# A two-layer decoder block on one core: the first attention begun inside the last pair of the first stage, with another cyclic order of its steps

## The chip, the cores and the metric

One Trainium2 chip, one of its cores. The metric is the device time of one launch in microseconds (us), here the median of several runs. A profile is one execution, recorded by the hardware profiler. The five engines are TensorE (PE; its weight loads are PEld), VectorE (DVE), ScalarE (ACT), GpSimd (POOL) and SyncE (SP).

## What is computed

Eight sequences (batches) of 128 tokens of width 256, `x`, pass six sublayers, each of the form x = x + f(layernorm(x)). Cut to what matters here:

```python
# 1: gated linear recurrence beside a gated MLP
f = tanh(h @ w_f); g = sigmoid(h @ w_i) * silu(h @ w_v)
state_t = f_t * state_{t-1} + g_t
x = x + silu((h @ w_q) * state) @ w_ro + ((h @ w_up) * silu(h @ w_gate)) @ w_down
# 2: attention with 16 heads of 16 to a context of 128 rows; qdq rounds a row to 8 bits by its maximum
q = qdq(h) @ qdq(wq).T + bq; k, v = split(ctx @ wkv.T + bkv)
x = x + qdq(softmax(q k / 4) v) @ qdq(wp).T + bp
# 3: 32 experts with room for 128 tokens each: the best 4 of 8 groups, then the best 4 experts of a token
scores = sigmoid(h @ gate_w.T); idx, w = route(scores + bias)
pos = place of the token among those that chose the expert (in order of tokens); kept if pos < 128
x = x + sum_k w_k * expert_idx_k(h) + relu2(h @ shared_up.T) @ shared_down.T
# 4, 5, 6: attention (layer 2), a decayed recurrence over the context, an 8-bit linear layer
```

## The kernel before

Everything is written out by hand: each engine has its own instruction list, and semaphores join them (`wait_ge`, `then_inc`). Token tiles are batches of 128. The parts:

- **First stage ("a")**, four pairs of batches. `pe_a_project` forms F, I, V, Q, G, U into PSUM banks 1 to 6 and transposes the next pair ahead of U. `act_a` takes the tanh, `dve_a` the products and the scan, `pe_a_down` the output projection into bank 7, `dve_a_residual` adds it to x. `dve_weights` quantises the attention's weights after pair 1; TensorE transposes them and spreads their scales (lines 1883 and 1889) after the last pair.
- **First attention ("b")**: steps s = 0 to 11 (`LAST` = 12), software pipelined. Step s prepares batch s (normalise on POOL, `dve_b_prep` quantises, TensorE turns it, projects keys and query, turns the query, projects the values), runs the four blocks (four heads each) of batch s-1, forms the output of batch s-2 (`pe_back`, `dve_attended`, quantise) and of s-3 (project, residual, statistics), and turns the normalised h of s-4 for the routing, with its gate product. A block n is scores (line 417, two of the banks 0 to 3), row maximum on VectorE (line 509, into `t_nm`), exp on ScalarE (line 473), turn (line 427, bank 4), copy (line 480), times values (line 439, bank 5). Bank 6 serves the bf16 turns, query, output, h turn and gate; bank 7 the keys, then the turned query, then the values, then the turned output. Each engine runs its list of a step in the order in which `pe_b_step`, `act_b_step`, `dve_b_step` and `pool_b_step` call it.
- **Routing ("c")**, in two halves of four batches: `dve_c_scores`, `dve_c_groups`, `dve_c_choose` (the chosen experts as a 0/1 table `c_oh` and its sum over the four places `c_sel`), `pe_c_pos` (counts by triangular products of `c_sel`), `dve_c_place` (place in the expert, tables `c_tok` and `c_at`, then weights and rows), `pe_c_invert` and `dve_c_slots` (which token fills which slot). Beside it the shared expert: `pe_c_up`, `act_c_shared`, `pe_c_down` into banks 4 to 7, `dve_c_shared`.
- **Experts ("x")**: POOL gathers the slots of an expert (`pool_x_gather`, line 1091), TensorE, ScalarE and VectorE work through the 32 experts; results go to memory and `pool_c_gather` fetches them for `dve_c_combine`. Then the second layer ("d", "e", "f"), which the change leaves alone.

## Time and profile before

| | us |
|---|---|
| median of 3 runs (lowest, highest) | 456.27 (454.34, 456.63) |
| the profiled execution: its time | 451.18 |
| its span, first to last instruction | 449.1 |
| TensorE busy | 348.1 (78%) |
| VectorE busy | 292.4 (65%) |
| ScalarE busy | 214.6 (48%) |
| GpSimd busy | 181.7 (40%) |
| mean granted TensorE clock | 0.855 of full |

Share of busy time is an average over stages with different limits. Times of rows are us from the span's start. L417 is line 417 of the kernel. PEclk is the share of TensorE's full clock that was granted in a stretch.

### The profile page before, as it was taken

What the parts mean: (1) busy time and instruction counts of PE and PEld (TensorE: products, weight loads), DVE (VectorE), ACT (ScalarE), POOL (GpSimd) and SP (SyncE); (2) the same over time, 40 slices, a digit from 0 to 9 for tenths busy, and PEclk for the clock granted to TensorE, in tenths of its full rate; (3) what the DMA queues carried; (4) which work ended last, traced back from release to release, by engine and by line L of the source; (5) the groups of instructions that cost most, each with busy time, mean ns of one, the idle gap of its engine ahead of it and who ended that gap; (6) DMA issues with size and microseconds to landing.
All of it is one profiled execution on the core that took longest, in us unless ns stands there. A gap on an engine that the chain in (4) does not pass through costs nothing.

```text
span 449.1 us, 7176 instructions
## 1 busy us (share of the span) xinstructions
PE 348.1 (78%) x2253; PEld 246.5 (55%) x2253; DVE 292.4 (65%) x744; ACT 214.6 (48%) x627; POOL 181.7 (40%) x255
## 2 busy tenths in 40 slices
PE   2999996888888889889989814998786778875221
PEld 2888884555565555475879703655454555543000
DVE  3556544447777687899435434456879879776893
ACT  1231221477677765324335400576765748654321
POOL 1300004433544411200777447635448435334673
PEclk9999999599999985899989975599988959568555
DMA  7980004100000005001497622211010000000001
GB/s 250 331 325 1 1 0 149 39 1 1 15 12 13 13 13 190 23 12 31 143 300 242 179 88 76 69 38 49 25 47 26 11 13 1 14 12 0 12 14 36
DMA packets 20213, 31.60 MB, mean 70 GB/s; under 512 B 3920, under 2 KB 12496, under 8 KB 20048
## 3 DMA queue, kind: packets, MB, share of 16 engines
q1 hardware_dynamic: 17104, 22.74, 14.6%
q0 software_dynamic: 3072, 8.39, 6.6%
q8 instruction: 19, 0.31, 0.3%
q14 instruction: 18, 0.15, 0.1%
HBM read 24.84 MB, written 6.29 MB: 69 GB/s over the span
## 4 chain that ended last, share of the span: by engine, by line
PE 48%; DVE 27%; issue 9%; POOL 5%; ACT 5%; DMA 5%; SPq 0%; DVEq 0%; ACTq 0%; POOLq 0%
PE scores L417 6%; PE scores L241 5%; PE bank L241 5%; PE bank L427 4%; DVE t_nm L509 3%; PE bank L439 3%; PE scores L839 3%; POOL e_x L1091 2%; DVE ln_st L162 2%; PE bank L253 2%; DMA e_x<-h_dram,c_slot 2%; PE bank L1170 2%; PE scores L902 2%; PE bank L912 2%; DVE x_sb L1079 2%
## 5 line engine op out<-in xcount | busy, mean ns | idle before, releaser
L473 ACT ACTIVATE t_pb<-scores,t_nm 128x128 f32<-128x128 f32 x256 | 73.9, 383 | 51.0 <-DVE t_nm L509 50.8
L509 DVE TENSOR_REDUCE t_nm<-scores 128x4 f32<-128x512 f32 x64 | 44.0, 688 | 43.5 <-PE scores L417 43.2
L170 POOL TENSOR_SCALAR ln_ve<-ln_mv 128x1 f32<-128x1 f32 x48 | 12.9, 268 | 134.7 <-DVE ln_mv L164 134.6
L417 PE MATMUL scores<-t_km,t_qT 32*128 32x256 f32 x256 | 51.1, 479 | 0.1
L427 PE MATMUL bank<-ident,t_pb 128*128 128x128 f32 x256 | 46.3, 311 | 1.8 <-ACT t_pt L480 1.3
L1091 POOL DMA_INDIRECT e_x<-h_dram,c_slot x32 | 30.7, 960 | 33.0 <-DVE c_slot L1065 23.5
L480 ACT COPY t_pt<-bank 128x512 f32<-128x512 f32 x64 | 39.7, 621 | 7.3 <-PE bank L427 7.3
L427 PEld LDWEIGHTS bank<-ident,t_pb 128*128 128x128 f32 x256 | 35.4, 162 | 8.3 <-issue 4.9
L1105 POOL DMA_INDIRECT w<-ye_dram,c_grow x32 | 32.1, 1004 | 18.5 <-DMA ye_dram<-w 10.8
L519 POOL TENSOR_TENSOR t_km<-t_kf,parity 128x256 f32<-128x256 f32 x24 | 15.8, 660 | 49.2 <-ACT t_kf L641 39.5
L439 PE MATMUL bank<-t_pt,t_v 128*32 128x128 f32 x512 | 30.6, 316 | 1.2 <-ACT t_pt L480 1.2
L172 POOL TENSOR_TENSOR ln_rstd<-ln_ve,half_pow 128x1 f32<-128x1 f32 x48 | 28.4, 591 | 4.0
L417 PEld LDWEIGHTS scores<-t_km,t_qT 32*128 32x128 f32 x256 | 21.8, 208 | 14.1 <-issue 9.2
L241 PE MATMUL scores<-scratch,w 128*128 128x256 f32 x96 | 24.4, 417 | 0.8 <-ACT scratch L261 0.8
L162 DVE BATCH_NORM_STATS2 ln_st<-x_sb 128x6 f32<-128x256 f32 x48 | 20.2, 421 | 6.4 <-DMA x_sb<-in_x 2.8
L932 ACT COPY scratch<-scores 128x256 f32<-128x256 f32 x32 | 11.8, 372 | 24.3 <-PE scores L892 23.9
L945 DVE TENSOR_TENSOR scratch<-scratch 128x128 f32<-128x128 f32 x32 | 9.4, 292 | 21.4 <-ACT scratch L938 21.4
L1079 DVE SCALAR_TENSOR_TENSOR x_sb<-w,c_wv,x_sb 128x256 f32<-128x256 f32 x32 | 16.1, 504 | 10.6 <-DMA w<-ye_dram,c_grow 10.1
L241 PEld LDWEIGHTS scores<-scratch,w 128*128 128x128 f32 x96 | 20.3, 212 | 4.4 <-issue 1.1
L241 PE MATMUL bank<-scratch,w 128*128 128x256 f32 x96 | 21.9, 379 | 0.0
L1170 PE MATMUL bank<-t_hT,wq 128*128 128x128 f32 x64 | 13.6, 378 | 7.6 <-DVE t_v L1287 7.5
L241 PEld LDWEIGHTS bank<-scratch,w 128*128 128x128 f32 x96 | 18.0, 190 | 2.3
(239 smaller groups left out, 769.9 us busy)
## 6 DMA issues: line engine op xcount, KB each, us to landing
ye_dram<-w SPq DMA_DIRECT2D x16, 256.0 KB, 3.0
e_w<-in_we SPq DMA_DIRECT2D x1, 2048.0 KB, 12.3
scratch<-in_we SPq DMA_DIRECT2D x1, 2048.0 KB, 9.2
t_km<-in_we SPq DMA_DIRECT2D x1, 2048.0 KB, 9.4
scratch<-in_we SPq DMA_DIRECT2D x4, 512.0 KB, 4.4
w<-in_w SPq DMA_DIRECT2D x1, 1280.0 KB, 8.2
x_sb<-in_x SPq DMA_DIRECT2D x4, 256.0 KB, 5.2
ctxT<-in_ctxT SPq DMA_DIRECT2D x1, 1024.0 KB, 7.4
```

The lines of the kernel that those rows point to most:

```text
L162: v.bn_stats(ln_st[:, i, :], x_sb[:, b, :]).then_inc(ln.stats, 1)
L172: g.tensor_tensor(ln_rstd[:, i:i + 1], ln_ve[:, i:i + 1], half_pow[:, 0:1], ALU.pow).then_inc(ln.rstd, 1)
L241: mm = pe.matmul(psA(A_OUT[name])[:, c, :], w0[:, k, mat, c * P:(c + 1) * P], a_hT[:, p % 2, k, :], start=(k == 0), stop=(k == KC - 1))
L417: mm = pe.matmul(score_banks(n)[:, i], att.qT[rows, b % 2, j // 2, :], att.km[rows, b % 2, j // 2 if b < BATCH else 0, :, :], start=True, ...
L427: mm = pe.transpose(turn_bank()[:, i, :], att.pb[:, n % 2, i, :], ident[:, :])
L439: mm = pe.matmul(bank[OUT][VC * i:VC * (i + 1), j * P:(j + 1) * P], att.v1[:, b % 3, keys_at(b, j) + i, :], att.pt[:, n % 2, i, :], start= ...
L473: act.activation(att.pb[:, n % 2, i, :], score_banks(n)[:, i // 2, i % 2, :], ACT.Exp, bias=att.nm[:, b % 2, h:h + 1]).then_inc(T.P, 1)
L480: act.copy(att.pt[:, n % 2], turn_bank()).then_inc(T.pt, 1)
L509: v.tensor_reduce(att.nm[:, b % 2, CH * j:CH * (j + 1)].rearrange("p (s h) -> p s h", s=2), score_banks(n), AX.X, ALU.max, negate=True).th ...
L1079: v.scalar_tensor_tensor(out=x_sb[:, b, :], in0=g_y[:, b % 2, k, :], scalar=c_wv[:, b, k:k + 1], in1=x_sb[:, b, :], op0=ALU.mult, op1=ALU. ...
L1091: g.indirect_dma_start(e_x[:, e % RING, :], None, h_dram, bass.IndirectOffsetOnAxis(ap=c_slot[:, e:e + 1], axis=0))\
L1105: g.indirect_dma_start(g_y[:, b % 2, k, :], None, ye_dram, bass.IndirectOffsetOnAxis(ap=c_grow[:, b, k:k + 1], axis=0))\
```

## The change

- **Last pair.** `dve_a` becomes three functions; `a_r` and `a_u2` get a second buffer. `pe_a_project` and `act_a` take a hook, through which the last pair is interleaved with the transposes and scales of the attention's weights and with keys, values and query of batch 0, in banks 0 and 1. The output projections of pairs 2 and 3 move into step 0 of the attention.
- **Cyclic order.** Step c runs the blocks of batch c; each batch's keys, values and query are made two steps ahead, its quantised input three ahead, its statistics up to six ahead. The lists of the four engines are in another order. `fill` makes TensorE wait for whoever reads bank 6 or 7 last.
- **Keys and values** lie side by side in one bank and are produced together; ScalarE reads the keys, then VectorE the values.
- **Gate** products come in groups: four tiles in step 7, three in step 10, one in step 11, and one exp for each group.
- **Routing.** The sum `c_sel` is gone: the count products run over `c_oh` (now bf16) once for each of the four places. Weights and rows of the choice (`dve_c_rows`) come after the slots of both halves. TensorE places half 1's counts after the first four shared output tiles and does the last four tiles behind the last expert.

Cut to its core:

```diff
-        def pe_a_project(pe, p):
+        def pe_a_project(pe, p, ahead=lambda name: None):
             pe.wait_ge(A.hTs, p + 1)
             for name, mat, free in (("F", 0, A.tf), ("I", 1, A.ti), ("V", 2, A.av), ("Q", 3, A.z),
                                     ("G", 4, A.gg), ("U", 5, A.u2)):
+                ahead(name)
                 if p >= 1:
                     pe.wait_ge(free, p)
                 if name == "Q" and p == 0:
...
+        emptied = {6: (A.u2, PAIRS), 7: (A.res, PAIRS)}
+
+        def fill(pe, n, by, count):
+
+            pe.wait_ge(*emptied[n])
+            emptied[n] = (by, count)
+
...
+        def pe_b_keys_values(pe, b):
+
+            if b:
+                fill(pe, 7, T.qT, KC * (b + 1))
+            out = in_bank7(b)
+            for c in range(KC):
+                for k in range(KC):
+                    mm = pe.matmul(out[:, c * P:(c + 1) * P], wk0[:, k, c * P:(c + 1) * P],
+                                   ctxT[:, k, b * P:(b + 1) * P], start=(k == 0), stop=(k == KC - 1))
+            mm.then_inc(T.K, 1)
+            for k in range(KC):
+                mm = pe.matmul(out[:, D:2 * D], ctxT[:, k, b * P:(b + 1) * P], wv0[:, k, :],
+                               start=(k == 0), stop=(k == KC - 1))
+            mm.then_inc(T.Vp, 1)
...
+        def pe_b_first(pe, name):
+
+            if name == "F":
+                pe_weights_turn(pe)
+            if name == "I":
+                pe_weights_rows(pe)
+            if name == "Q":
+                pe.wait_ge(qs.evacrow, 1)
+                pe.wait_ge(ld.kv0, 80)
+                pe_b_enter(pe, 0)
+                pe.wait_ge(A.tf, PAIRS)
+                pe_b_keys_values(pe, 0)
+            if name == "G":
+                pe_b_query(pe, 0)
+            if name == "U":
+                pe.wait_ge(T.q1, 1)
+                pe_b_enter(pe, 1)
+                pe_b_turn_query(pe, 0)
+
+        def pe_b_step(pe, c):
+
+            def of(b, part):
+                if 0 <= b < BATCH:
+                    part(pe, b)
+
+            def block(part, b, j):
+                if 0 <= b < BATCH:
+                    part(pe, GROUPS * b + j)
+
+            if c == 0:
+                pe.wait_ge(T.hT, 2)
+            block(pe_scores, c, 0)
+            if c == 0:
+                pe_a_down(pe, PAIRS - 2)
+                pe.wait_ge(A.ti, PAIRS)
+                pe.wait_ge(A.av, PAIRS)
+                block(pe_scores, c, 1)
+                pe_b_query(pe, 1)
+                pe_a_down(pe, PAIRS - 1)
+                pe_b_enter(pe, 2)
+                pe.wait_ge(A.z, PAIRS)
+                block(pe_turn, c, 0)
+                block(pe_scores, c, 2)
+                pe_b_keys_values(pe, 1)
+            block(pe_values, c - 1, 0)
+            of(c - 3, pe_b_leave)
+            if c:
+                of(c + 1, pe_b_turn_query)
+                block(pe_turn, c - 1, 2)
+                block(pe_values, c - 1, 1)
+                block(pe_scores, c, 1)
+                of(c - 2, pe_b_back)
+                of(c + 2, pe_b_query)
+                block(pe_turn, c - 1, 3)
+                block(pe_values, c - 1, 2)
+                block(pe_scores, c, 2)
+                block(pe_turn, c, 0)
+            if 0 <= c - 4 < BATCH:
+                fill(pe, 6, C.hT, c - 3)
+                pe_c_turn(pe, c - 4)
+            if c == BATCH - 1:
+                pe_c_gate(pe, range(HALF), 1)
+            if c == BATCH + 2:
+                pe_c_gate(pe, range(HALF, BATCH - 1), 2)
+                pe_c_pos(pe, 0)
+            if c == BATCH + 3:
+                pe_c_gate(pe, [BATCH - 1], 3)
+            block(pe_values, c - 1, 3)
+            if c:
+                of(c + 2, pe_b_keys_values)
+                of(c + 3, pe_b_enter)
+            block(pe_scores, c, 3)
+            block(pe_turn, c, 1)
+            if c == 0:
+                pe_b_turn_query(pe, 1)
+                pe_b_query(pe, 2)
+                pe_b_keys_values(pe, 2)
+                pe_b_enter(pe, 3)
+            of(c - 2, pe_b_leave_turn)
+            for m in shared_parts(c):
+                pe_c_up(pe, 0, [m])
```

```diff
+        def dve_b_step(v, c):
+
...
+            maximum(0)
+            of(c - 3, dve_b_leave)
+            if c == 0:
+                dve_a_residual(v, PAIRS - 2)
+                dve_b_query(v, 1)
+                dve_b_stats(v, 4)
+                dve_b_stats(v, 5)
+            of(c + 3, dve_b_prep)
+            maximum(1)
+            if c:
+                of(c + 2, dve_b_query)
+            of(c - 2, dve_b_attended)
+            if c == 0:
+                dve_a_residual(v, PAIRS - 1)
+            maximum(2)
+            of(c + 6, dve_b_stats)
+            of(c - 2, dve_b_quant_out)
+            if c == 0:
+                dve_b_values(v, 1)
+                dve_b_query(v, 2)
+            of(c + 2, dve_b_values)
+            maximum(3)
+            of(c - 3, dve_b_residual)
...
+        def pool_b_step(g, c):
+
+            if 0 <= c + 5 < BATCH:
+                pool_b_norm(g, c + 5)
+            if 0 <= c + 2 < BATCH:
+                key_copies(g, c + 2, 0, T.km0)
+                key_copies(g, c + 2, 1, T.km1)
+            if 0 <= c - 3 < BATCH:
+                pool_rstd(g, 2, c - 3)
+                if c - 3 < BATCH - 1:
+                    norm(g, 2, c - 3, h3[:, c - 3, :])
+            if 0 <= c + 1 < BATCH:
+                g.wait_ge(LN.h, BATCH + c + 2)
+                g.tensor_tensor(x_sb[:, c + 1, :], x_sb[:, c + 1, :], bp, ALU.add).then_inc(T.xb, 1)
 
         C = sems("c", "hTp hT lg ex route placed sel pos grow at inv idx hst sup_ rel sq sdn shy "
...
+        def pe_c_gate(pe, tiles, count):
+
+            fill(pe, 6, C.ex, count)
+            pe.wait_ge(C.hT, tiles[-1] + 1)
+            if tiles[0] == 0:
...
+        def pe_c_counts(pe, half, of, first):
+
+            out = bank[2][:, 0:HALF * EXPERTS].rearrange("p (b e) -> p b e", b=HALF)
+            for b in range(HALF if of < half else HALF - 1):
+                at = b + 1 if of == half else 0
+                for k in range(TOPK):
+                    pe.matmul(out[:, at:, :], onesb[:, :],
+                              c_ohs[of][:, TOPK * b + k, :].unsqueeze(1).to_broadcast([P, HALF - at, EXPERTS]),
+                              start=(first and b == 0 and k == 0), stop=False, skip_group_check=True)
...
+        def dve_c_rows(v, half):
+
+            tiles = slice(HALF * half, HALF * (half + 1))
+            c_p4 = c_p4s[half]
+            done(v, v.tensor_tensor(k4(c_tmp), k4(c_ohs[half]), c_sgs[half].unsqueeze(2).to_broadcast(full4), ALU.mult),
+                 v.tensor_scalar(bk(c_pc[:]), bk(c_p4[:]), float(CAP - 1), None, ALU.min))
+            done(v, v.tensor_reduce(bk(c_w4[:]), c_tmp, AX.X, ALU.add))
+            v.scalar_tensor_tensor(out=bk(c_grow[:, tiles, :]), in0=bk(c_idxfs[half][:]), scalar=float(CAP),
```

```diff
+                dve_a_states(v, p)
+                if p == PAIRS - 1:
+                    v.wait_ge(cst.vones, 7)
+                    dve_b_values(v, 0)
+                dve_a_gated(v, p)
+                if p == PAIRS - 1:
+                    v.wait_ge(qs.evacrow, 1)
+                    dve_b_query(v, 0)
...
-                dve_b_step(v, s)
+                    v.wait_ge(ld.kv0, 80)
+                    v.tensor_scalar(bq0[:, :], bq0[:, :], ATT_SCALE, None, ALU.mult).then_inc(cst.vones, 1)
+                if p == PAIRS - 2:
+                    for b in range(4):
+                        dve_b_stats(v, b)
+                    dve_b_prep(v, 0)
+                    dve_b_prep(v, 1)
+            dve_b_prep(v, 2)
+            for c in range(LAST):
+                dve_b_step(v, c)
             dve_c_scores(v, 1)
             dve_c_groups(v, 1)
...
-            pe.wait_ge(A.tf, PAIRS)
-            for n in range(2 * KC):
-                mm = pe.matmul(bank[1][:, n * P:(n + 1) * P], ones[:, :], qw_diag[:, n, :], start=True, stop=True)
-            mm.then_inc(qs.row, 1)
-            pe_a_down(pe, PAIRS - 1)
-            pe.wait_ge(qs.evacT, 1)
-            pe.wait_ge(qs.evacrow, 1)
-            pe.wait_ge(A.res, PAIRS)
-            pe.wait_ge(ld.kv0, 80)
-            for s in range(LAST):
-                pe_b_step(pe, s)
+            pe_a_project(pe, PAIRS - 1, lambda name: pe_b_first(pe, name))
+            for c in range(LAST):
+                pe_b_step(pe, c)
             pe_c_down(pe, range(HALF))
+            pe_c_pos(pe, 1)
             pe_c_invert(pe, 0)
             pe_c_up(pe, 1, range(SC // 2))
-            pe_c_pos(pe, 1)
+            pe_c_invert(pe, 1)
             pe_c_up(pe, 1, range(SC // 2, SC))
-            pe_c_invert(pe, 1)
-            pe_c_down(pe, range(HALF, BATCH))
```

TensorE from the last pair on, before (L1883 and L1889 are the weights' transposes and scales, L253 the output projection, L417 scores of a block):

```order
L241 MATMUL scores<-scratch,w 128x256 x12
L241 MATMUL bank<-scratch,w 128x256 x12
L253 MATMUL bank<-w,scratch 128x256 x8
L1883 MATMUL scores<-identb,qw_b 128x128 x8
L1889 MATMUL scores<-hT,ones 128x128 x4
L253 MATMUL bank<-w,scratch 128x256 x8
L558 MATMUL bank<-identb,zq_q 128x128 x2
L567 MATMUL bank<-ctxT,wk 128x128 x4
L572 MATMUL bank<-qwT,t_hTb 128x256 x2
L589 MATMUL bank<-ident,t_q 128x128 x2
L600 MATMUL bank<-wv,ctxT 128x256 x2
L417 MATMUL scores<-t_km,t_qT 128x256 x2
```

And with the change (L350 and L359 the weights, L609 to L644 batch 0's query, keys and values, L455 scores):

```order
L350 MATMUL scores<-identb,qw_b 128x128 x8
L241 MATMUL scores<-scratch,w 128x256 x4
L359 MATMUL scores<-hT,ones 128x128 x4
L241 MATMUL scores<-scratch,w 128x256 x8
L609 MATMUL scores<-identb,zq_q 128x128 x2
L620 MATMUL scores<-ctxT,wk 128x128 x4
L624 MATMUL scores<-wv,ctxT 128x256 x2
L241 MATMUL bank<-scratch,w 128x256 x4
L634 MATMUL scores<-qwT,t_hTb 128x256 x2
L241 MATMUL bank<-scratch,w 128x256 x4
L609 MATMUL scores<-identb,zq_q 128x128 x2
L644 MATMUL scores<-ident,t_q 128x128 x2
```

and from there, with no row left out, to the turn of block 0:

```order
L241 MATMUL bank<-scratch,w 128x256 x4
L455 MATMUL scores<-t_km,t_qT 128x256 x2
L253 MATMUL bank<-w,scratch 128x256 x8
L455 MATMUL scores<-t_km,t_qT 128x256 x2
L634 MATMUL bank<-qwT,t_hTb 128x256 x2
L253 MATMUL bank<-w,scratch 128x256 x8
L609 MATMUL bank<-identb,zq_q 128x128 x2
L465 MATMUL bank<-ident,t_pb 128x128 x4
```

The weights' work stands behind the projection of F, batch 0's between those of V and U, and the scores of block 0 ahead of both output projections.

VectorE in a full attention step, before, from the quotient (L533), behind the fourth row maximum, to the next step's first (L509); L191 to L201 are a quantisation, of the next batch's input (zq) and of an output (zo):

```order
L533 TENSOR_TENSOR t_o<-bank,t_rs 128x256
L191 TENSOR_REDUCE zq_am<-t_h 128x1
L193 TENSOR_SCALAR zq_s<-zq_am 128x1
L196 RECIPROCAL zq_r<-zq_s 128x1
L198 TENSOR_SCALAR zq_i<-t_h,zq_r 128x256
L201 TENSOR_SCALAR zq_q<-zq_i 128x256
L191 TENSOR_REDUCE zo_am<-t_o 128x1
L193 TENSOR_SCALAR zo_s<-zo_am 128x1
L196 RECIPROCAL zo_r<-zo_s 128x1
L198 TENSOR_SCALAR zo_i<-t_o,zo_r 128x256
L201 TENSOR_SCALAR zo_q<-zo_i 128x256
L509 TENSOR_REDUCE t_nm<-scores 128x4
```

With the change, from a step's first row maximum (L549) to its third (L866 the output's scale, L858 the query's, L570 and L573 the quotient):

```order
L549 TENSOR_REDUCE t_nm<-scores 128x4
L866 SCALAR_TENSOR_TENSOR t_y<-bank,zo_s,qw_row 128x256
L191 TENSOR_REDUCE zq_am<-t_h 128x1
L193 TENSOR_SCALAR zq_s<-zq_am 128x1
L196 RECIPROCAL zq_r<-zq_s 128x1
L198 TENSOR_SCALAR zq_i<-t_h,zq_r 128x256
L201 TENSOR_SCALAR zq_q<-zq_i 128x256
L549 TENSOR_REDUCE t_nm<-scores 128x4
L858 SCALAR_TENSOR_TENSOR t_q<-bank,zq_s,qw_row 128x256
L570 RECIPROCAL t_rs<-bank 128x16
L573 TENSOR_TENSOR t_o<-bank,t_rs 128x256
L549 TENSOR_REDUCE t_nm<-scores 128x4
```

The quantisation of a coming batch moved from behind the last maximum to before the second, the quotient from behind the last to before the third; nothing long stands ahead of the first.

TensorE between the last gate product and the experts, before (L839 shared expert, L849 its output, L883 inversion, L865 and L869 counts):

```order
L816 MATMUL bank<-gate,hT 128x32 x2
L849 MATMUL bank<-sdown,w 128x256 x16
L883 MATMUL scores<-c_tok,e_x 128x32 x16
L839 MATMUL scores<-hT,sup 128x512 x4
L865 MATMUL scores<-c_sel,onesb 128x128 x4
L865 MATMUL scores<-c_sel,onesb 128x96
L865 MATMUL scores<-c_sel,onesb 128x64
L865 MATMUL scores<-c_sel,onesb 128x32
L869 MATMUL scores<-c_sel,before 128x128
L839 MATMUL scores<-hT,sup 128x512 x4
L883 MATMUL scores<-c_tok,e_x 128x32 x16
L849 MATMUL bank<-sdown,w 128x256 x16
```

With the change (L1048, L1058, L1102, L1069 and L1086 in the same roles):

```order
L1023 MATMUL bank<-gate,hT 128x32 x2
L1048 MATMUL scores<-hT,sup 128x512 x4
L1058 MATMUL bank<-sdown,w 128x256 x16
L1069 MATMUL scores<-c_oh,onesb 128x128 x16
L1069 MATMUL scores<-c_oh,onesb 128x96 x4
L1069 MATMUL scores<-c_oh,onesb 128x64 x4
L1069 MATMUL scores<-c_oh,onesb 128x32 x4
L1086 MATMUL scores<-c_oh,before 128x128 x4
L1102 MATMUL scores<-c_tok,e_x 128x32 x16
L1048 MATMUL scores<-hT,sup 128x512 x4
L1102 MATMUL scores<-c_tok,e_x 128x32 x16
L1048 MATMUL scores<-hT,sup 128x512 x4
```

The counts of half 1 are now 32 products, directly behind the four shared output tiles; the other 16 output matmuls are gone from here.

## Rows read from the trace of the kernel before

**Rows 1.** Timeline, hand-over of the stages: start us, length us, engine, line, op, tiles

```profile
51.54 5.34 PE L241 MATMUL scores<-scratch,w 128*128 128x256 f32 x24
...
77.78 0.70 PE L417 MATMUL scores<-t_km,t_qT 32*128 32x256 f32 x4
...
90.93 0.69 DVE L509 TENSOR_REDUCE t_nm<-scores 128x4 f32<-128x512 f32 x1 [1.72 <-PE scores L417]
```

**Rows 2.** Windows: us; PE, PEld, DVE, ACT, POOL busy (x); PEclk; DMA share, GB/s

```profile
80.00:82.00 2.00, 1.67 (x9) 1.68 (x10) 0.87 (x2) 1.24 (x5) 0.00 (x0) 0.51 0.05 18
...
116.00:127.90 11.90, 10.38 (x95) 6.79 (x93) 8.92 (x25) 8.90 (x29) 5.92 (x9) 1.00 0.04 14
...
164.00:166.00 2.00, 1.32 (x10) 0.70 (x6) 1.83 (x9) 1.08 (x4) 0.00 (x0) 0.84 0.00 0
...
182.00:184.00 2.00, 1.62 (x9) 0.93 (x7) 1.86 (x16) 0.20 (x1) 0.74 (x1) 0.89 0.18 63
```

**Rows 3.** Chain that ended last, in order of time: start us, us, what

```profile
128.88 0.69 DVE t_nm L509
...
140.75 0.69 DVE t_nm L509
```

**Rows 4.** Timeline, last row maximum to first expert gather

```profile
171.81 0.69 DVE L509 TENSOR_REDUCE t_nm<-scores 128x4 f32<-128x512 f32 x1 [1.18 <-PE scores L417]
...
188.18 3.68 PE L839 MATMUL scores<-hT,sup 128*128 128x512 f32 x8
...
195.27 0.23 DVE L973 TENSOR_SCALAR scratch<-scratch 128x128 f32<-128x128 f32 x1
...
198.12 0.42 DVE L992 TENSOR_TENSOR scratch<-scratch 128x256 f32<-128x256 f32 x1
...
203.31 1.05 DVE L1011 TENSOR_REDUCE c_sel<-scratch 128x128 bf16<-128x512 f32 x1
...
209.14 0.68 DVE L1015 TENSOR_TENSOR scratch<-scratch 128x512 f32<-128x512 f32 x1
...
210.22 7.17 PE L849 MATMUL bank<-sdown,w 128*128 128x256 f32 x32 [0.58 <-ACT w L925]
...
212.00 0.19 DVE L1062 SCALAR_TENSOR_TENSOR c_spare<-scores,home 128x32 f32<-128x32 f32 x1
...
212.71 1.20 POOL L1091 DMA_INDIRECT e_x<-h_dram,c_slot  x1 [23.51 <-DVE c_slot L1065]
```

**Rows 5.** Timeline of POOL, last expert gather

```profile
251.93 0.94 POOL L1091 DMA_INDIRECT e_x<-h_dram,c_slot  x1 [0.30 <-PE scores L892]
```

**Rows 6.** Timeline, a full attention step, some of TensorE's groups

```profile
115.73 0.28 PE L558 MATMUL bank<-identb,zq_q 128*128 128x128 bf16 x2 [0.82 <-DVE zq_q L201]
...
115.85 1.11 PE L567 MATMUL bank<-ctxT,wk 128*128 128x128 f32 x8
...
116.80 0.38 PE L572 MATMUL bank<-qwT,t_hTb 128*128 128x256 bf16 x2
...
117.02 0.60 PE L427 MATMUL bank<-ident,t_pb 128*128 128x128 f32 x4
...
117.55 0.43 PE L439 MATMUL bank<-t_pt,t_v 128*32 128x128 f32 x8
...
117.90 0.70 PE L417 MATMUL scores<-t_km,t_qT 32*128 32x256 f32 x4
...
118.53 0.29 PE L582 MATMUL bank<-identb,zo_q 128*128 128x128 bf16 x2
...
121.78 1.09 PE L600 MATMUL bank<-wv,ctxT 128*128 128x256 f32 x4
...
124.69 0.66 PE L448 MATMUL bank<-ident,t_ot 128*128 128x128 f32 x4 [0.39 <-DVE t_v L708]
...
125.19 0.38 PE L807 MATMUL bank<-ident,h 128*128 128x128 f32 x2
```

**Rows 7.** One line's instructions: duration ns min/median/max, first and last start us

```profile
L701 DVE TENSOR_TENSOR x_sb<-x_sb,t_y x8: 424/636/855, 110.9 to 186.8; 128x256 f32<-128x256 f32 x8
```

524 lines of the change are left out of this document (254 added, 270 removed).

## The prediction

> **What bounds the kernel now.** I read the page first (time by engine, costliest groups), then the windows by stage, then the chain of waits inside one attention step, then the timeline from the last attention block to the first expert gather. The first stage is bound by TensorE: 24 matmuls, the first three projections of the last pair, take 5.34 us back to back [rows 1], and the other pairs are the same. The hand-over to the first attention is bound by latency: from 62 us on the last projection is done, and the first scores start at 77.78, the fourth row maximum of batch 0 only at 90.93 [rows 1]. Along the way TensorE's granted clock falls to half (0.51 at 80 us) [rows 2].
>
> A full attention step takes 11.87 us: its first row maximum stands at 128.88 and the next one's at 140.75, both in the chain that ended last [rows 3]. In such a step VectorE is busy 8.92 us, ScalarE 8.90, TensorE 10.38 [rows 2]: none of them fills it. VectorE's fixed order does: the back transposes wait for the value add, then two normalisations by its quotient and both quantisations run before it comes to the next row maximum. After the last block (its maximum is at 171.81) 40.9 us of routing follow until the first expert gather at 212.71 [rows 4]. From there POOL sets the pace: its 32nd gather starts at 251.93 [rows 5], 39.2 us later, 1.26 a gather.
>
> **The last pair and the first step.** TensorE starts the pair at 51.7 as before. Ahead of its last projection it now also does the weights' 8 transposes (0.12 for two, 0.48), their 4 row products (0.95, like the keys' 8 passes), batch 0's query transposes twice (0.12 each) and their turn (0.22), keys and values (0.95 + 0.94) and query (0.22), about 4.0 us by an attention step's own rows [rows 6]; with some 0.4 us of waits the last projection ends near 66.5 instead of 62. VectorE adds four batches' statistics and two quantisations of 1.43 ahead of the pair and comes to the pair's first product at about 59.3, where the third tanh has just ended: nothing late. The queries of batch 0 are turned at 64.8 and copied by ScalarE behind the last tanh, so the first scores start at about 66.6, **11 us earlier**. POOL's key copies are free long before.
>
> The last two output projections of the first stage (16 of those matmuls each, two thirds of 5.34 less the last one's drain, 3.45) now stand inside attention step 0, so that is not all gain. TensorE's list there: 4 scores of 0.63, 2 turns of 0.53, 2 x 3.45, 2 x 1.89 keys and values, 3 small queries and turns of 0.22, two of 0.12, sum 15.2, and some 1.1 of waits (for the residual, for the copies of the keys): the step ends at 82.9. The fourth maximum waits on VectorE for the values of batch 2 and starts at 83.9, against 90.93: **7.0 us gained**. The clock, dense since 51, should not fall. Step 1, without output work, ends at 92.6, with its last maximum at 92.4.
>
> **The steady step.** By start to start [rows 6]: scores 0.63, turn 0.53, values 0.35, four times each, 6.04; keys 0.95, values' projection 0.94 (1.09 long against the keys' 1.11), query and output 0.22 each, back transposes 0.50, the query's and h's turns at half the back transposes' 0.50, some 0.22 each, and the two bf16 turns 0.12 each: **9.55 us**, gates apart. Laying the new lists of the three engines side by side with these prices, by hand, TensorE never waits long: the exponentials of block 0 are through 0.8 us before scores 2 want them, VectorE's order (leave, quantise, maximum, query, quotient, maximum, quantise, values, maximum, residual) reaches each maximum within 0.1 us of ScalarE being free, and VectorE keeps under 1 us of slack. Values now wait until ScalarE has read the keys, since both lie in one bank: 0.65 us on VectorE, inside that slack. So the bound moves to TensorE. Steps 2 to 7, with what each lacks at the ends: 9.1, 9.3, 9.55, 9.4, 7.3 (no projections) and 10.0 (four gates of 0.6 and a wait for the last h), 54.7. I add 0.3 a step for hand-offs that are closer than such a sum sees, 56.5, and the last maximum stands at **148.9 instead of 171.81, 22.9 us gained**. The gates: one group of four instead of four times one costs the same products; it saves waits alone, which the steps above already don't have.
>
> The row of the residual add shows 0.42 to 0.85 us for one form [rows 7]: it is twice as long in the full steps, when POOL works beside it. By the Trainium skill, "SBUF — State Buffer", section "Who interferes with whom", a VectorE instruction with two SBUF inputs is blocked for the whole of a GpSimd instruction that reads SBUF. The row agrees in kind. By that rule the denser steps would block more of VectorE's adds, by up to POOL's longest of 1.25 us; VectorE's slack would be gone and a step would take about 0.3 us more, 2 us in all. I keep the row's 0.43, which the slack takes.
>
> **From the last maximum to the gather.** Here the change takes and gives. Taken out of VectorE's path: the count of choices (1.05, at 203.31), and for both halves the weights and rows, 209.14 to 212.00, 2.86 [rows 4]. Put in: the scores and group ranks of half 0, 195.27 to 198.12 (2.85) and about 3.0, which before stood between the maxima; and one more step lies between the last block and its output. By VectorE's list (residual, leave, quotient, quantise, residual, scores, groups, and so on) the last batch's leave comes 17 to 18 us after the last maximum. TensorE meanwhile has about 1 us of work in 8: the turn of h 5 waits in bank 6 for the leave that stands behind the group ranks. So its clock will fall as it did at 80 us. Then the shared product takes 3.6 us, the group of three gates 2.6, and the 20 count products (four times as many, one for each place) about 2.2, all ahead of VectorE's placing, which I put at 24.9 us after the last maximum. Placing half 0 ends at 29.1; the last gate's exponential, behind a second shared product and its square, at 31.1. Half 1: scores, groups and choice 8.0, so 39.1. But TensorE does shared parts 2 and 3 first (3.68 for two at full clock), waits for their squares, and then four tiles of the shared output, 7.17 us [rows 4], and only then the 32 counts of half 1 (at 0.05 to 0.07 each, 1.6 to 2.2; no row has them in this form, the three and four count products of before are the nearest): done about 45 us after the last maximum. VectorE waits 5 us there. Placing (3.9), inversion, the shared parts between, and the slots follow: gather at **50.4 us after the last maximum, 9.5 later than the 40.9 of before**. Sum: 148.9 + 50.4 = 199.3 against 212.71, 13.4 earlier.
>
> **Behind the gather** POOL's 32 gathers take the same 39 us; TensorE has the second half of the shared output (7.17) no longer ahead of expert 0 but behind expert 31, where before it stood idle for 13 us until the next attention. It ends 6 us before that, and its two adds on VectorE end just as the last piece of the first combination lands. The last experts' weights are asked for about 6 us later relative to the gathers and are needed 25 us after. The rows and weights of the choice must be there 51 us later. Nothing gained, nothing lost, so I take 13 us.
>
> **The time.** The profiled execution took 451.2 us (span 449.1) and comes to 438.2; the median of the three runs, 456.27, is 5.1 us longer than that execution, and I take the same difference off it: 443.3.
>
> **The rivals.**
> (a) *The period stays near the old one.* If another loop than VectorE's order holds the step (a turn's copy, POOL's copies), the step stays between 10.8 and 11.87. For it: in the old step TensorE's groups often show an issue gap of 0.2 to 0.3 in front of them; against: their start to start already holds it. At 11.0 the four full steps cost 7 us more than I sum, the last two 1: 451. At 11.87 the last maximum is at 164.7 and the gather at 215.1, 2.4 later than now: 458.7, no change or just slower.
> (b) *The route at half clock, slower than before.* TensorE's clock stays at half from its idle stretch on until the gather. It was at half from 165.4 to 182.4, 17 us, over this same stretch of the program [rows 2]. Price: shared parts 2 and 3 +3.6, the four output tiles +7.2, counts +2, the two shared parts behind them +3.7, in all +16.5: gather at 215.8, 3.1 us later than now, 459.4. It eats the gain from 13.4 us of such cost on. Against it: from 19 us after the last maximum TensorE's list is dense, and in the row of 182 us a dense stretch brought the clock back.
> (c) *The clock falls already in steps 6 and 7*, which have no projections, as it did at 165.4 in the last step with blocks. Step 7 at half costs 16.6 us instead of 10 and step 6 some 1.5: +8, 451.
> (d) *Full clock through the tail*: TensorE's 8.4 us of shared, gate and count products at half become 4.2, and VectorE's waits shrink as much: 439.
>
> **How the numbers follow.** Forecast 443.3 with a range of its own from 440 to 448: chance 0.52. (d) 0.12. (a) at around 451, 0.12; at the old period 0.05. (b) 0.06. (c) 0.13. For the range, 8 in 10: 437 takes in (d) with the hand-offs' 1.8 us not needed; 453 takes in (c) and the milder (a). A measurement of this kernel tells about 0.5%, 2.3 us, from no change. Faster by more (under 454.0): the forecast, (d), (c) and the milder (a), less 0.04 for the ends of the last two that pass 454, 0.85. Slower by more (over 458.6): (b) and 0.02 of the old period, 0.08. The same: 0.04 and 0.03, 0.07.
>
> **What would show it.** Right: first scores near 66.6 and the clock at 1.0 from 66 to 140; distance between the first maxima of two steps near 9.9, with VectorE waiting for scores and not TensorE for VectorE; last maximum near 149; a wait of VectorE of about 5 us for the counts of half 1, behind the four output tiles; POOL's first gather near 199; from it to the second layer's first transposes 60.6 us as before. Wrong: a period over 10.8; half clock before the last block; a gather before 192 or after 207; experts that take other than 51 us from the first gather to the first combination.

## The result, and the profile after

The changed kernel takes **437.12 us** (median of 4 runs, 434.31 to 444.51). The ratio to the kernel before, run on the same chips, is **0.964, 95% interval 0.958 to 0.970**: faster. The median is 6.2 us under the forecast's 443.3 and only 0.12 us inside its range of 437 to 453; it counts one slow run (444.51, 2.3% over the fastest), without which the median is 435.79, below that range. The profiled execution took 434.3 us (span 432.3) against 451.2 (449.1) before. All times inside a trace below are of profiled executions.

The hand-over, in the timeline of the changed kernel (start us, length us, engine, line, op, tiles, idle time before and what ended it):

```profile
64.91 0.70 PE L455 MATMUL scores<-t_km,t_qT 32*128 32x256 f32 x4
65.54 3.72 PE L253 MATMUL bank<-w,scratch 128*128 128x256 f32 x16
...
70.05 3.71 PE L253 MATMUL bank<-w,scratch 128*128 128x256 f32 x16
...
82.45 1.28 DVE L549 TENSOR_REDUCE t_nm<-scores 128x4 f32<-128x512 f32 x2
```

The first scores start at 64.91 instead of 77.78, the fourth row maximum at 82.45 instead of 90.93 [rows 1]: 8.5 us gained. Not all of it is the change's. The transposes of the last pair's input, the last piece on TensorE that both kernels have alike, stand at

```profile
44.77 0.60 PE L224 MATMUL scores<-ident,scratch 128*128 128x128 f32 x4
```

in the changed kernel and at

```profile
45.92 0.60 PE L225 MATMUL scores<-ident,scratch 128*128 128x128 f32 x4
```

in the kernel before. That 1.15 us is a difference between executions: in the eleven other executions that have the changed kernel's code up to there they stand at 45.29 to 46.03, and in rows_late, which has the old code, at 44.47. From these transposes to the fourth maximum it takes 37.7 us instead of 45.0, 7.3 less. Next the steady steps, as windows from one fourth maximum to the next (columns as in [rows 2]), the last line being step 7, which has no projections:

```profile
101.10:110.60 9.50, 9.50 (x94) 6.45 (x90) 7.05 (x20) 8.49 (x29) 1.85 (x4) 1.00 0.01 3
110.60:120.35 9.75, 9.75 (x96) 6.67 (x92) 8.04 (x24) 8.80 (x30) 3.97 (x7) 1.00 0.04 15
137.40:147.96 10.56, 9.78 (x88) 6.61 (x89) 5.85 (x16) 7.74 (x25) 2.74 (x4) 0.90 0.05 16
```

TensorE is busy 9.75 of 9.75 us, where it was 10.38 of 11.90; VectorE 8.04, and it now waits instead. One step on VectorE:

```profile
123.01 0.69 DVE L549 TENSOR_REDUCE t_nm<-scores 128x4 f32<-128x512 f32 x1 [0.42 <-PE scores L455]
...
125.24 0.69 DVE L549 TENSOR_REDUCE t_nm<-scores 128x4 f32<-128x512 f32 x1 [0.33 <-PE scores L455]
...
129.06 0.42 DVE L850 TENSOR_TENSOR t_v<-bank,rows 128x256 f32<-128x256 f32 x1 [1.70 <-ACT t_kf L764]
129.41 0.68 DVE L549 TENSOR_REDUCE t_nm<-scores 128x4 f32<-128x512 f32 x1
```

The reader is to see two waits for scores and one of 1.70 us for the keys' copy, none of which lengthens the step (pe_more, below). The stretch from the last maximum to the first gather answers to [rows 4]:

```profile
147.27 0.69 DVE L549 TENSOR_REDUCE t_nm<-scores 128x4 f32<-128x512 f32 x1 [2.93 <-PE scores L455]
...
161.96 0.69 PE L1012 MATMUL bank<-ident,h 128*128 128x128 f32 x2 [5.70 <-DVE t_y L866]
...
168.65 0.48 DVE L866 SCALAR_TENSOR_TENSOR t_y<-bank,zo_s,qw_row 128x256 f32<-128x256 f32 x1 [1.38 <-PE bank L659]
...
170.43 2.74 PE L1023 MATMUL bank<-gate,hT 128*128 128x32 f32 x12 [0.55 <-ACT hT L1029]
...
174.27 0.69 DVE L1247 TENSOR_TENSOR scratch<-c_oh,scores 128x512 f32<-128x512 bf16 x1 [3.43 <-PE scores L1090]
...
179.87 0.23 DVE L1193 TENSOR_SCALAR scratch<-scratch 128x128 f32<-128x128 f32 x1 [1.47 <-ACT scratch L1035]
...
184.46 7.17 PE L1058 MATMUL bank<-sdown,w 128*128 128x256 f32 x32 [1.35 <-ACT w L1144]
191.47 1.43 PE L1069 MATMUL scores<-c_oh,onesb 128*128 128x128 bf16 x28
...
193.18 0.69 DVE L1247 TENSOR_TENSOR scratch<-c_oh,scores 128x512 f32<-128x512 bf16 x1 [4.55 <-PE scores L1086]
...
198.21 1.36 POOL L1311 DMA_INDIRECT e_x<-h_dram,c_slot  x1 [26.63 <-DVE c_slot L1285]
```

It takes 50.9 us instead of 40.9. TensorE waits 5.70 us for the leave (L866, the scaled output of the attention), which VectorE does behind the group ranks, then VectorE waits four times for TensorE, 1.38, 3.43, 1.47 and 4.55 us. The windows of the same stretch show the clock (the column behind POOL's), and the last line is the start of the second layer:

```profile
148.00:152.00 4.00, 4.00 (x30) 2.28 (x28) 1.38 (x4) 2.49 (x7) 2.04 (x3) 0.50 0.00 0
160.00:164.00 4.00, 0.69 (x2) 0.29 (x2) 3.62 (x13) 0.37 (x1) 0.00 (x0) 0.50 0.07 23
164.00:168.00 4.00, 3.77 (x7) 1.54 (x8) 3.09 (x18) 0.37 (x1) 2.03 (x3) 0.50 0.00 0
...
180.00:184.00 4.00, 3.11 (x8) 1.09 (x6) 3.69 (x14) 2.05 (x4) 0.00 (x0) 1.00 0.00 0
258.00:283.00 25.00, 22.13 (x124) 15.14 (x126) 12.25 (x30) 11.02 (x36) 14.79 (x19) 0.65 0.20 58
```

The same stretch of the same code took another time in other executions: 48.75 us in dve_more, 48.76 in hand_late, 49.41 in hand_fill, 50.50 in quant_late and 50.98 in pe_more. Two rows of dve_more:

```profile
147.73 0.69 DVE L550 TENSOR_REDUCE t_nm<-scores 128x4 f32<-128x512 f32 x1 [2.40 <-PE scores L456]
...
196.48 1.36 POOL L1316 DMA_INDIRECT e_x<-h_dram,c_slot  x1 [25.16 <-DVE c_slot L1290]
```

There the group of three gates runs at full clock, 1.50 us instead of 2.74, and VectorE waits 1.52 for the counts of half 0 instead of 3.43. So 2.2 us of the 50.9 come and go with the clock, and a gain in this stretch has to be held against this spread.

Behind the gather (POOL's timeline: the last expert gather and the first of the combination):

```profile
237.55 0.99 POOL L1311 DMA_INDIRECT e_x<-h_dram,c_slot  x1 [0.30 <-issue]
...
248.19 0.95 POOL L1325 DMA_INDIRECT w<-ye_dram,c_grow  x1 [9.65 <-DMA ye_dram<-w]
```

The last gather starts 39.3 us after the first, as before (39.2).

### The profile page after: what moved, and what is told of

It reads as the page before. It is cut to its first block, busy times and chain, and to the rows that moved or that the text cites. A ratio compares the mean times of both kernels' runs of the same rounds, so it can differ in the third digit from the quotient of the medians.

```text
span 432.3 us, 7249 instructions
## 1 busy us (share of the span) xinstructions
PE 340.5 (79%) x2292; PEld 243.0 (56%) x2292; DVE 290.3 (67%) x742; ACT 213.3 (49%) x622; POOL 184.5 (43%) x255
## 4 chain that ended last, share of the span: by engine, by line
PE 58%; DVE 20%; issue 8%; DMA 5%; POOL 5%; ACT 4%; SPq 0%; DVEq 0%; ACTq 0%; POOLq 0%
PE scores L455 8%; PE bank L465 6%; PE scores L241 5%; PE bank L241 5%; PE bank L477 4%; PE bank L253 3%; PE scores L1048 3%; POOL e_x L1311 3%; PE bank L1390 3%; DMA e_x<-h_dram,c_slot 2%; DVE ln_st L162 2%; PE bank L486 2%; DVE x_sb L1299 2%; DVE t_nm L549 2%; PE bank L620 2%
## 5 line engine op out<-in xcount | busy, mean ns | idle before, releaser
L549 DVE TENSOR_REDUCE t_nm<-scores 128x4 f32<-128x512 f32 x64 | 43.8, 686 | 28.2 <-PE scores L455 28.1
L455 PE MATMUL scores<-t_km,t_qT 32*128 32x256 f32 x256 | 47.7, 450 | 0.7 <-ACT t_pb L511 0.5
L465 PE MATMUL bank<-ident,t_pb 128*128 128x128 f32 x256 | 45.1, 305 | 0.9 <-ACT t_pt L518 0.6
L518 ACT COPY t_pt<-bank 128x512 f32<-128x512 f32 x64 | 38.6, 603 | 9.1 <-PE bank L465 9.1
L465 PEld LDWEIGHTS bank<-ident,t_pb 128*128 128x128 f32 x256 | 33.0, 157 | 10.5 <-issue 5.6
L477 PE MATMUL bank<-t_pt,t_v 128*32 128x128 f32 x512 | 29.3, 304 | 0.9 <-ACT t_pt L518 0.9
L455 PEld LDWEIGHTS scores<-t_km,t_qT 32*128 32x128 f32 x256 | 20.4, 194 | 13.0 <-issue 8.4
L241 PE MATMUL scores<-scratch,w 128*128 128x256 f32 x96 | 23.4, 402 | 0.8 <-ACT scratch L261 0.8
L241 PEld LDWEIGHTS scores<-scratch,w 128*128 128x128 f32 x96 | 19.2, 203 | 4.0 <-issue 1.1
```

The costliest lines, as they stand in the source:

```text
L241: mm = pe.matmul(psA(A_OUT[name])[:, c, :], w0[:, k, mat, c * P:(c + 1) * P], a_hT[:, p % 2, k, :], start=(k == 0), stop=(k == KC - 1))
L455: mm = pe.matmul(score_banks(n)[:, i], att.qT[rows, b % 2, j // 2, :], att.km[rows, b % 2, j // 2 if b < BATCH else 0, :, :], start=True, ...
L465: mm = pe.transpose(turn_bank()[:, i, :], att.pb[:, n % 2, i, :], ident[:, :])
L477: mm = pe.matmul(bank[OUT][VC * i:VC * (i + 1), j * P:(j + 1) * P], att.v1[:, b % 3, keys_at(b, j) + i, :], att.pt[:, n % 2, i, :], start= ...
L518: act.copy(att.pt[:, n % 2], turn_bank()).then_inc(T.pt, 1)
L549: v.tensor_reduce(att.nm[:, b % 2, CH * j:CH * (j + 1)].rearrange("p (s h) -> p s h", s=2), score_banks(n), AX.X, ALU.max, negate=True).th ...
```

## The experiments

Each is an edit of the changed kernel, except rows_late, which edits the kernel before; hand_fill builds on hand_late, and tail_counts, tail2 and tail2_fill put several edits together. Ratios are to the kernel before on the same chip.

**pe_more: more work on TensorE.** Each key pass of batches 3 to 7 is issued twice.

```diff
-            for c in range(KC):
+            for c in [c for _ in range(2 if b >= 3 else 1) for c in range(KC)]:
```

> The changed kernel with the eight key passes of batches 3 to 7 done twice (the same result, written twice), one extra group in each of steps 1 to 5. By its own rows such a group takes 0.98 to 0.99 us of TensorE, start to start. Theory (TensorE fills the steady step, every extra matmul lengthens it): the distance between fourth maxima of steps 1 to 5 grows by 0.95 to 1.0 each, from 9.24, 9.52, 9.74, 9.74 to about 10.2, 10.5, 10.7, 10.7, and the last maximum comes 4.8 us later, at about 152.1 instead of 147.3; device time about 5 us over the changed kernel. Rival (VectorE's fixed order or a latency loop still sets the step, as before the change): TensorE has room, the distances stay within 0.3, the last maximum within 1.5 us of 147.3.

Measured: 444.9 us, ratio 0.989 (0.976 to 1.002). This execution reached its first maximum 1.0 us later than the changed kernel's. The distances between fourth maxima are 10.13, 10.41, 10.63 and 10.64, each 0.89 longer, and the last maximum stands at

```profile
152.76 0.69 DVE L549 TENSOR_REDUCE t_nm<-scores 128x4 f32<-128x512 f32 x1 [2.97 <-PE scores L455]
```

4.5 us later after that 1.0 is taken off. TensorE has no room: the theory holds.

**dve_more: more work on VectorE**, three idle reductions ahead of the value add.

```diff
             v.wait_ge(T.Vp, b + 1)
+            if b >= 3:
+                v.tensor_reduce(pad[:, 0:1], ones[:, :], AX.X, ALU.add)
+                v.tensor_reduce(pad[:, 1:2], rows[:, 0, :], AX.X, ALU.add)
+                v.tensor_reduce(pad[:, 2:3], rows[:, 0, :], AX.X, ALU.add)
             v.wait_ge(T.kf, KC * (b + 1))
```

> The changed kernel with three idle reductions on VectorE (128 and twice 256 columns, about 1.1 us together by the rows of its other reductions) ahead of the value add of batches 3 to 7, where the trace shows VectorE waiting 1.3 to 1.7 us for ScalarE's keys. Theory (VectorE has slack, TensorE sets the step): distances stay within 0.1, the last maximum at 147.3 to 147.8. Rival (VectorE's order is as tight as TensorE): the distances grow by about 1.1 in steps 1 to 5, the last maximum at about 152.8.

Measured: 436.0 us, ratio 0.970 (0.956 to 0.983). From the second step on the distances are 9.24, 9.52, 9.74 and 9.74, to the hundredth those of the changed kernel. The last maximum stands at 147.73, in an execution that also began 1.0 us later. From the start of the first idle reduction to the value add it is 0.86 us (1.1 is the sum of the three lengths), and the value add stands where it stood, measured from the maxima. VectorE's room in a steady step is thus at least 0.86 us. Since pe_more finds no room on TensorE, the wait for the keys' copy, which one bank for keys and values makes, costs nothing.

**quant_late: one piece of VectorE's old order.**

```diff
             of(c + 6, dve_b_stats)
-            of(c - 2, dve_b_quant_out)
...
             maximum(3)
+            of(c - 2, dve_b_quant_out)
             of(c - 3, dve_b_residual)
```

> The changed kernel with one piece of VectorE's order put back to where it was before the change: the quantisation of an attention's output behind the step's last row maximum, not ahead of it. Nothing else changes, VectorE does the same work. Theory (the gain of the steady steps comes from VectorE's order, since TensorE's list waits for what stands late there): TensorE waits at the end of each of steps 2 to 7 for the quantised output, about 2.1 us each (0.6 of the maximum and 1.4 of the quantisation, then the transpose), the distances grow from about 9.5 to 11.6, and the last maximum comes about 10 us later, at 157 to 158. Rival (the gain comes from the smaller work on each engine and the clock, not from VectorE's order): distances within 0.5, last maximum before 150.

Measured: 463.5 us, ratio 1.031 (1.018 to 1.044): slower than the kernel before. TensorE's waits, and the windows of two stretches at half clock and, between them, of step 4 at full clock:

```profile
PE bank L652 <- DVE zo_q L201: 12.8, 7, 2.1
...
104.00:116.00 12.00, 12.00 (x71) 7.34 (x72) 4.92 (x12) 7.32 (x23) 0.00 (x0) 0.50 0.00 1
...
118.82:130.74 11.92, 9.90 (x95) 6.63 (x92) 8.41 (x23) 8.80 (x29) 3.95 (x7) 1.00 0.04 12
...
160.00:173.00 13.00, 12.43 (x69) 8.36 (x67) 2.18 (x5) 5.63 (x18) 1.12 (x2) 0.50 0.04 12
```

The mechanism is the theory's, and at full clock so is its size: step 4 takes 11.92 us instead of 9.74, 2.2 more, where 2.1 was expected. The sum over the steps is not. TensorE waits 1.7 to 2.1 us for the quantised output in each of steps 2 to 6, 10.0 together. But the last maximum comes 26.0 us later (173.25), 0.8 of it from a later start. The other 15 go with the granted clock: it was 1.00 through these steps in the changed kernel, and here it is at half for 12 us and again for 13, in both of which TensorE is nearly always busy. At half clock the same matmuls take about twice as long (four of 128x512 3.72 us against 1.94, in the rows of fill below), so those 25 us alone hold some 12 us of loss (an estimate).

**hand_late: the opening behind the last pair.** On TensorE, and in the same way on the other two engines:

```diff
-            pe_a_project(pe, PAIRS - 1, lambda name: pe_b_first(pe, name))
+            pe_a_project(pe, PAIRS - 1)
+            for name in "FIQGU":
+                pe_b_first(pe, name)
```

> The changed kernel with the first attention's opening (the weights' transposes and row products, batch 0's query, keys and values) put behind the last pair's projections on TensorE, and correspondingly on ScalarE and VectorE, no longer between them; the two last output projections stay inside step 0. Theory (the hand-over is bound by latency, so what stands between the projections is hidden): the projections end near 62 instead of 66.5, but the chain of turn, row products, query, turned query and copies starts only then: first scores at 70 to 72 instead of 66.5, the last maximum 3.5 to 5.5 us later than 147.3, device time 3.5 to 6 us more. Rival (only TensorE's sum of work counts, wherever it stands): first scores within 1 us of 66.5, same time.

Measured: 449.05 us, ratio **0.999** (0.994 to 1.004). With this one part undone no gain is left in device time (in the trace the first gather still comes 5.5 us earlier than before, at 207.21, but its second layer took 1.9 longer). Timeline and a window:

```profile
65.08 1.13 PE L359 MATMUL scores<-hT,ones 128*128 128x128 f32 x8 [2.46 <-ACT qwT L365]
...
73.37 1.22 PE L455 MATMUL scores<-t_km,t_qT 32*128 32x256 f32 x4 [0.81 <-ACT t_hTb L755]
74.53 6.45 PE L253 MATMUL bank<-w,scratch 128*128 128x256 f32 x16
...
94.17 1.28 DVE L549 TENSOR_REDUCE t_nm<-scores 128x4 f32<-128x512 f32 x2
...
76.00:80.00 4.00, 4.00 (x11) 3.19 (x10) 0.00 (x0) 0.50 (x2) 0.00 (x0) 0.50 0.00 0
```

The first scores come 8.5 us late, the fourth maximum 11.7, and the last one 11.2, where I had expected 3.5 to 5.5. Of each, 1.3 is a later start (the transposes of the last pair's input stand at 46.03 instead of 44.77), so the part undone costs 10.5 at the fourth maximum: the waits add up to more than I summed, and then the 16 matmuls of the output projection, 3.72 us in the changed kernel, take 6.45 at half clock.

**hand_fill: the late opening with idle matmuls in its waits.** They compute nothing that is used.

```diff
+                for _ in range(idle):
+                    pe.matmul(bank[2][:, 0:D], ctxT[:, 0, 0:P], wv0[:, 0, :], start=True, stop=True)
```

> The kernel of the late hand-over (opening behind the last pair) with 23 idle matmuls (128x256) where TensorE waits between 62 and 74 us; they compute nothing that is used. In the late hand-over the first scores come 7.4 us later than in the changed kernel, the fourth maximum 11.7, with the granted clock at 0.80 to 0.50 from 64 to 80 us. Theory (7.4 is latency, and the other 4.3 are step 0 at half clock, which follows from TensorE's idling): first maximum as in the late hand-over or up to 0.5 later (74.6 to 75.1), the clock 1.00 to 84 us, the fourth maximum 7 to 8 us after the changed kernel's 82.5 instead of 11.7, device time 4 us less than the late hand-over's. Rival (step 0 is long for its own waits in that order): the fourth maximum within 1 us of the late hand-over's 94.2.

Only the hand-over is read from this execution. Timeline and window:

```profile
76.41 0.69 DVE L549 TENSOR_REDUCE t_nm<-scores 128x4 f32<-128x512 f32 x1 [2.51 <-PE scores L455]
...
93.20 1.28 DVE L549 TENSOR_REDUCE t_nm<-scores 128x4 f32<-128x512 f32 x2
...
76.00:80.00 4.00, 4.00 (x22) 3.02 (x18) 0.69 (x1) 1.14 (x4) 0.00 (x0) 1.00 0.01 4
```

The clock stays at 1.00, and from first to fourth maximum it takes 16.8 us instead of 19.5: the fallen clock was 2.8 us of hand_late's loss, not 4.3. But the idle matmuls stood in the chain's way by 1.8 (first maximum at 76.41 instead of 74.63), so only 1.0 is won at the fourth maximum. In time (447.5 us, ratio 0.998, 0.990 to 1.005) nothing can be told. The latency of the opening is the larger part: of the 10.5 us, 6.1 are there at the first maximum, 2.8 are the clock, and the 1.6 left over are longer waits of step 0 in that order.

**counts_first: two output tiles behind the counts.**

```diff
-            pe_c_down(pe, range(HALF))
+            pe_c_down(pe, range(HALF // 2))
             pe_c_pos(pe, 1)
             pe_c_invert(pe, 0)
-            pe_c_up(pe, 1, range(SC // 2))
+            pe_c_down(pe, range(HALF // 2, HALF))
             pe_c_invert(pe, 1)
-            pe_c_up(pe, 1, range(SC // 2, SC))
+            pe_c_up(pe, 1, range(SC))
```

> The changed kernel with one thing moved on TensorE: of the four tiles of shared output only two stand ahead of the counts of half 1, the other two between the two halves' inversion matmuls, and the second half's shared parts all behind. In the changed kernel VectorE waits 4.55 us for those counts. Theory (the shared output ahead of the counts is what it waits for): TensorE does two tiles, 3.6 us, exactly while VectorE chooses, the counts of 1.5 us start when the choice is there, the wait falls from 4.55 to about 2, and the first gather comes 2.5 to 3 us earlier; since expert 0 then finds about 3 us more of shared parts ahead of it, some of it may be lost, but POOL sets the pace of the gathers: device time 2 to 3 us under the changed kernel. Rival (the experts start when TensorE has done its shared parts, whichever way they are ordered): first gather earlier, but the first experts, and with them the combination, at the same time as now, device time the same.

Measured: 432.6 us, ratio 0.958 (0.950 to 0.965).

```profile
187.99 0.69 DVE L1247 TENSOR_TENSOR scratch<-c_oh,scores 128x512 f32<-128x512 bf16 x1 [1.10 <-PE scores L1086]
...
193.05 1.36 POOL L1311 DMA_INDIRECT e_x<-h_dram,c_slot  x1 [21.69 <-DVE c_slot L1285]
```

The wait is 1.10 instead of 4.55 us, so 3.45 of the forecast's "5 us behind the output tiles" are shown to be their place in TensorE's list. The gather comes 45.3 us after the last maximum, 5.6 less than in the changed kernel's execution; the 2.2 beyond the wait were there before half 1's scores, where the clock happened to be back sooner. Against dve_more's 48.75 it is the wait's 3.45 alone. The rival came true in one half: the first transposes of expert 0 start at 199.94, just as in dve_more, though the gather is 3.4 us earlier; the first combination does come 3.4 earlier (243.55 against 246.93). The device time's interval overlaps that of the changed kernel.

**tail: VectorE's routing in another order.**

```diff
-            if c == BATCH:
+            if c == BATCH + 1:
                 dve_c_scores(v, 0)
+            if c == BATCH + 2:
                 dve_c_groups(v, 0)
-            if c == BATCH + 1:
+                norm(v, 2, BATCH - 1, h3[:, BATCH - 1, :])
                 dve_c_choose(v, 0)
-            if c == BATCH + 2:
+                dve_c_scores(v, 1)
                 dve_c_place(v, 0)
```

(the inversion's table of half 0 follows the choice of half 1, and TensorE's last gate and third shared part stand ahead of half 0's counts)

> The changed kernel with VectorE's work of routing in another order behind the last block: the scores of half 0 behind the attention outputs 6 and 7, its ranks and choice behind the last residual, the scores of half 1 ahead of the placing of half 0, the inversion's table of half 0 behind the choice of half 1; the last gate on TensorE ahead of the counts of half 0. Theory (what lengthened the stretch to 50.9 us is that half 0's scores and ranks stand ahead of outputs 6 and 7, so that TensorE idles, its clock falls and VectorE then waits for outputs, counts and the last gate, 1.4, 3.4 and 1.5 us): VectorE is then busy nearly throughout, the first gather comes 5 to 8 us earlier relative to the last maximum (43 to 46 us), the wait for half 1's counts stays at 3 to 5; device time 5 to 8 us less than the changed kernel. Rival (the stretch is bound by VectorE's sum of work): under 2 us.

Measured: **427.5 us, ratio 0.951 (0.943 to 0.960)**.

```profile
171.68 0.23 DVE L1195 TENSOR_SCALAR scratch<-scratch 128x128 f32<-128x128 f32 x1 [2.17 <-ACT scratch L1037]
...
185.66 0.69 DVE L1249 TENSOR_TENSOR scratch<-c_oh,scores 128x512 f32<-128x512 bf16 x1 [0.94 <-PE scores L1088]
...
190.69 1.36 POOL L1314 DMA_INDIRECT e_x<-h_dram,c_slot  x1 [25.47 <-DVE c_slot L1288]
```

The gather comes 42.9 us after the last maximum instead of 50.9, and 7.5 earlier in all. Against the 48.75 to 50.98 us that the unchanged stretch took elsewhere, the edit is worth 5.9 to 8.1. Of the four waits the one for half 0's counts is gone, that for the last output is 0.28, that for the last gate 2.17, and that for half 1's counts 0.94: I had left it at 3 to 5, but TensorE now comes to its output tiles 7.5 us earlier, at 176.95.

**tail_counts: both.**

> Both of the two edits before together. Theory: they are separate waits, so the gains add: first gather 7 to 10 us earlier relative to the last maximum, near 41 to 44 us, device time 427 to 431. Rival: the order alone already hides the wait, the sum is no better than the larger of the two.

Measured: 429.5 us, ratio 0.954 (0.948 to 0.960). The gather comes at 187.64, 40.1 us after the last maximum, and VectorE no longer waits for any count. The combination's first gather starts 2.0 us earlier than in tail (238.90 against 240.92), not 3.0. Expert 0 finds four shared parts ahead of it and starts 6.9 us behind the gather instead of 3.5; but counts_first has that too and lost nothing at the combination, so the cause of the missing 1.0 is not shown. In device time the two cannot be told apart.

**fill: idle matmuls where TensorE waits 5.70 us.** 22 of them, 128x256, ahead of the turn of h 5.

> The changed kernel with 22 idle matmuls (128x256, about 0.24 us each at full clock, some 5.3 us) where TensorE idles 5.7 us behind the last block, into a free bank. They compute nothing that is used. Theory (TensorE's granted clock falls to 0.50 because it idles there, and what it then does at half clock, 3.7 us of shared product and 2.7 of gates, holds VectorE): the granted clock from 156 to 176 is at or near 1.00 instead of 0.50, the shared product takes 1.9, the gates 1.4, and the first gather comes 3 to 4 us earlier. Rival (the clock does not matter there, since VectorE's own work ends last; or the clock falls for another reason): the clock as before or the gather within 1 us.

Measured: 434.1 us, ratio 0.958 (0.948 to 0.969). Windows:

```profile
160.00:164.00 4.00, 4.00 (x20) 3.53 (x19) 3.65 (x13) 0.00 (x0) 0.00 (x0) 1.00 0.11 33
...
172.00:176.00 4.00, 3.38 (x12) 1.49 (x9) 3.68 (x5) 0.77 (x2) 0.00 (x0) 0.70 0.09 33
```

The clock is 1.00 from 156 to 168 and the shared product takes 1.94 instead of 3.72, so idling is what lets it fall. But it dips again to 0.70, and the gather comes 2.1 us earlier (196.07), not 3 to 4. Even this 2.1 is no gain that is shown: the stretch from the last maximum takes 48.83 us, and dve_more and hand_late have 48.75 and 48.76 without idle matmuls. The rows say why it could not be more:

```profile
155.38 9.66 PE L728 MATMUL scores<-wv,ctxT 128*128 128x256 f32 x44
164.88 0.38 PE L1016 MATMUL bank<-ident,h 128*128 128x128 f32 x2
```

Each of the 22 f32 matmuls shows as two, of 0.22 us, so they fill 9.66 us and not the 5.3 that I had planned. The leave is done at 161.2, and the turn of h 5 behind them starts 3.7 us after that, where it starts 0.1 behind it in dve_more. In device time the change is not resolved, and how idle matmuls of the right length would do is left open.

**rows_late: the weights off the path, in the kernel before.**

```diff
             dve_c_slots(v)
+            dve_c_rows(v, 1)
             dve_c_shared(v)
```

> The kernel before, with one part of the change alone: the weights and the rows of the second half's choice (2.86 us on VectorE, 209.14 to 212.00 in its trace) stand behind the slots instead of ahead of them. Theory (they are on the path to the first gather and nobody needs them there): the first gather comes 2.9 us after where it now stands relative to the last maximum, less, i.e. 38.0 instead of 40.9, if TensorE's inversion is done by then; device time 2 to 3 us less. Rival (the inversion, which needs TensorE's turn behind shared parts, ends last): under 1 us.

Measured: 449.5 us, ratio 0.999 (0.992 to 1.006): no gain in time. In the trace the gather comes 37.2 us after the last maximum instead of 40.9, 3.7 less. The edit made 2.3 of that: from the start of the inversion's table of half 1 to the slots it takes 2.82 us (202.64 to 205.46) instead of 5.14 (206.86 to 212.00), the 2.86 less a new wait of 0.46 for the inversion. The other 1.4 stands ahead of it, where the code is that of before. The gain is not seen in the span, for the second layer then ran at half clock. Its first 25 us:

```profile
266.00:291.00 25.00, 22.87 (x104) 15.09 (x104) 10.55 (x26) 9.91 (x31) 13.36 (x17) 0.50 0.20 58
```

The second layer took 183.2 us from its first transposes to the end (183.7 in hand_fill, at the same 0.50), against 175.8 in the profiled execution of the kernel before, with the same code. So a gain of 2.3 us is shown here on its path, and neither shown nor excluded in device time.

**tail2 and tail2_fill.** The second half's first shared part goes ahead of the output tiles; the other version also has 4 and 8 idle matmuls.

> The changed kernel with both edits of the tail (VectorE's routing in another order, two shared output tiles ahead of the counts and two behind), and the second half's first shared part ahead of the output tiles, where TensorE waited 1.35 us. Theory: in the version with both edits the gather came 3 us earlier than with VectorE's order alone, but the first combination only 2.0, since all four shared parts stood ahead of expert 0. With one of them moved into the wait, gather at 187.6 as in the version with both edits, the first expert's transposes 1.5 us earlier than there (193.0 instead of 194.5), the first combination 0 to 1 us earlier; device time 427 to 429. Rival (POOL's gathers pace the experts): the combination as in the version with both edits.

> The kernel before this one with 12 idle matmuls behind the last block (4 ahead of the last turn of the output's codes, 8 ahead of the turn of h 5), which compute nothing that is used. Theory: the granted clock between 156 and 168 goes from about 0.79 and 0.64 to 1.00; VectorE waits there only about 1 us for TensorE in all, so the gather comes 0 to 1.5 us earlier, device time within 1.5 us. Rival (the idle matmuls stand in the way of the chain turn, copy, product of the last output): gather 0.5 to 2 us later.

Measured: 428.6 us, ratio 0.953 (0.940 to 0.966), and 430.2 us, 0.959 (0.947 to 0.970). The gathers come 44.3 and 41.1 us after the last maximum, and tail_counts had 40.1. tail2 differs from tail_counts only behind 173 us, and yet its gather is 4.0 us later (191.66 against 187.64), since VectorE waited 1.13 and 3.75 us for the last output and the last gate, instead of 0.19 and 0.49. The same windows of tail_counts and of tail2 say why:

```profile
160.00:164.00 4.00, 2.81 (x11) 1.20 (x9) 3.53 (x14) 1.60 (x3) 1.59 (x3) 0.87 0.19 69
164.00:168.00 4.00, 3.47 (x18) 1.95 (x17) 3.72 (x19) 1.13 (x3) 0.84 (x2) 1.00 0.00 2
```

```profile
160.00:164.00 4.00, 3.37 (x7) 0.96 (x6) 2.63 (x12) 1.23 (x2) 1.38 (x1) 0.50 0.21 74
164.00:168.00 4.00, 3.45 (x14) 3.06 (x14) 3.72 (x14) 0.62 (x2) 0.90 (x2) 0.50 0.00 0
```

With the same instructions the clock came back to 1.00 in one execution (at 161) and stayed at half for 10 us more in the other (to 171). The idle matmuls of tail2_fill hold it at 1.00 from 156 to 172 us. The moved shared part shows where expert 0 starts, 5.2 us behind the gather instead of 6.9, in both versions. At the combination it is not resolved: 50.5 and 51.5 us behind the gather, against 51.3 in tail_counts.

## Why the prediction was right, and where it was off

**The opening inside the last pair**: right. Fourth maximum forecast at 83.9, measured at 82.45; first scores forecast at 66.6, measured at 64.91. Of both differences 1.15 us is luck, since this execution came to the last pair that much earlier than that of the kernel before. Measured from there the gain at the fourth maximum is 7.3 us, forecast 7.0. What is left, 0.5 us at the first scores, is about the 0.4 of waits that I had added and that fell into TensorE's own work. What I did not see is how much hangs on it: by hand_late, 10.5 us at the fourth maximum once the later start is taken off, 9.0 at the gather, 12.9 of span (3.3 of it in the second layer, which has the same code), and by the ratios all of the gain. The new order without the early opening reaches its fourth maximum later than the old kernel did, 94.17 against 90.93. Most of what hand_late loses is the opening's latency (7.2 us at the first scores, the later start taken off), 2.8 the clock that falls in its waits (hand_fill).

**The steady step**: right. Forecast 9.55 with 0.3 a step for hand-offs, measured 9.24, 9.52, 9.74, 9.74, 7.3 and 10.6, sum 56.1 against 56.5. pe_more and dve_more show the bound: TensorE has no room and VectorE at least 0.86 us; whether the "under 1 us" of the text is the whole of it was not measured. quant_late shows that VectorE's order was what held the step, and that the order's price is paid twice, as a wait and as clock. It puts back one piece of the old order and not the whole, so how much of the 11.87 each other piece made was not measured. Rival (a) is out. The last maximum came at 147.27, forecast 148.9.

**The Trainium skill's rule on shared ports** ("SBUF — State Buffer", "Who interferes with whom"): by it I had weighed 0.3 us a step, and kept to the row. The residual add in the changed kernel:

```profile
L873 DVE TENSOR_TENSOR x_sb<-x_sb,t_y x8: 414/421/674, 110.5 to 169.2; 128x256 f32<-128x256 f32 x8
```

**The way to the gather**: the sum was right, 50.4 forecast and 50.9 measured, first gather at 198.2 against 199.3. The wait for half 1's counts was forecast at 5 us and is 4.55. Of the rivals on the clock, (b) did not come: it was back at 1.00 by 180 us. (c) came in part: the clock read 0.74 between 144 and 148 and 0.50 to 152, at the end of step 7, which took 10.6 us instead of 10.0. That is this execution's: nine others with the same step 7 took 10.04 to 10.11, and pe_more 10.62. (d), full clock through the tail, did not come either, though its 439 lies nearer to the measured time than the forecast: the clock was at 0.50 from 160 to 176. The sum's closeness is in part luck, since the same code takes 48.75 to 50.98 us by its clock. The runs also show that this stretch was bound neither by VectorE's sum nor by TensorE's, but by their order: tail takes 5.9 to 8.1 us off it with the same work.

**Behind the gather** I said nothing gained, nothing lost. The second layer's first transposes stood 59.7 us after the first gather, 0.9 less than before; over the executions of this code it was 59.6 to 61.0, so this too is no effect of the change. From there to the end it took 174.4 us against 175.8. This 1.4 I do not credit to the change: over the versions run here the same code took 173.9 to 177.9 us with a granted clock of 0.62 to 0.66 in its first 25 us, and 183.2 and 183.7 with 0.50.

**The sum.** The profiled execution was forecast at 438.2 and took 434.3: 1.1 of the difference is the gather's 198.2 for 199.3, 0.9 the stretch to the second layer, 1.4 the second layer, the rest rounding. The gather's 1.1 is the earlier start, and the other two are within what executions of the same code differ by, so in the trace no step of the sum was clearly off. For the median I had added 5.1 us, the distance of the three runs from their profiled execution; it was 2.8. Both differences go the same way, and the median came out under the 440 to 448 to which I gave the largest chance, 0.52, and just inside the whole range: the direction and the mechanisms were right, that the range held is luck. The parts, as the two traces have them, weigh thus: 8.5 us at the fourth maximum, 16.1 from there to the last (64.8 us instead of 80.9), and 10.0 given back up to the gather, in which some 2.3 to 2.9 won by the weights off the path are already counted (rows_late, and the 2.86 of their rows). The middle one is firm: rows_late repeats the 80.9 to 0.01 us. The first holds the 1.15 of the earlier start and some 1.4 of clock, since rows_late, with the old code, needs 43.6 us from the last pair's transposes to the fourth maximum and not 45.0; the last holds up to 2.2 of clock. The parts don't add up one by one, since a wait that is closed can also hold the clock up.

**A better version.** tail, at 0.951 (0.943 to 0.960), beats the kernel before, and by its trace it is 5.9 to 8.1 us better than the changed one up to the gather. In device time that is likely and not shown: the changed kernel's ratio is 0.964 (0.958 to 0.970), and the two intervals overlap between 0.958 and 0.960.

## What to carry to other kernels

When an order is rearranged, ask of every engine what stands behind the piece that came earlier: here half 0's scores and ranks, harmless between maxima, stood ahead of two outputs that TensorE needed, and cost 6 to 8 us. Find the bound of a steady loop by adding a known price to one engine at a time. Before a difference between two traces is put down to an edit, look at the same stretch in executions that don't have the edit: here fill's 2.1 us vanish and tail's 8.0 become 5.9 to 8.1. And where a chain of short steps opens a stage, interleave it with the last work of the stage before: its latency is hidden there and TensorE's clock is kept for what follows.

## What was not expected of the hardware

A wait of only 1.7 to 2.1 us of TensorE once a step, with TensorE busy in between, went with half clock for 12 and 13 us in quant_late. Two executions with the same instructions up to 173 us (tail_counts and tail2) had granted clocks of 0.87 and 0.50 between 160 and 164 us, and their gathers lay 4.0 us apart. The second layer's start ran at 0.50 in rows_late and hand_fill and at 0.62 to 0.66 elsewhere, with 7.4 us between rows_late and the kernel before. On this kernel a path that is 2.3 us shorter can thus be shown in a trace and not in the device time of a dozen runs.
